# Three groups' projection weights kept whole in float32, and their loads and the cache gathers moved to the beginning of an adapter and paged-attention kernel

## The chip, the cores and the metric

One Trainium2 chip, all 8 of its cores, one sequence of the batch on each. Nothing is exchanged between cores. The metric is the device time of the slowest core, in microseconds (us). TensorE is PE in the profile, its weight loads PEld, VectorE DVE, ScalarE ACT, GpSimd POOL, SyncE SP.

## The reference, cut to what matters

```python
# one sequence: x is 128 x 512
x = x + einsum('ij,kj->ik', x, weight[adapter_id])       # weight 512 x 512, y = this sum
q = rope(rmsnorm(y @ Wq.T, q_norm_w))                    # 32 heads of 128
k = rope(rmsnorm(y @ Wk.T, k_norm_w)); v = y @ Wv.T      # 8 heads of 128
k_all = concat(k_cache[pages], k); v_all = concat(v_cache[pages], v)   # 512 cached + 128 new keys
probs = softmax(q @ k_all.T * SCALE, masked beyond cache_seqlens)
out = y + (probs @ v_all) @ Wo.T
```

Four query heads share one key and value head. Such a set is a group, and there are 8 groups.

## The kernel before, in words

**How a product is made.** Most products run on PE in the type fp32r. To come near float32, each operand is split: ACT copies it to fp32r (its high part, `w_hi`, `yT_hi`, ...), DVE or POOL subtracts that copy from the whole (its low part, `w_lo`, `yT_lo`, ...), and PE adds three products: high by low, high by high, low by high (`project`, lines 1176 to 1182). A few products are plain float32: the adapter's (line 1118), a product with the identity that adds x (line 1111) and all transposes ("turns"), which are products with the identity.

**Steps.** `run_steps` goes through steps n = -1 to 8, and each engine has its own hand-written order within a step. Step n computes the scores of group n, the projections of group n + 1 (called m) and the values and output product of group n - 1 (called p). Steps -1 and 0 are the head of the kernel and have orders of their own (`first_rotations` on DVE, `first_scores` on all engines).

**Weights.** `w_raw` has two slots, each for one group's weights of queries (`QW` = 512 columns) and of keys and values (`KVW` = 256 columns), four chunks (`HC`) of 128 rows each. `wkv_high` and `wq_high` on ACT and `wkv_low` and `wq_low` on DVE and POOL split them. A projection is `project_kv(m)` (256 columns) and `project_q(m, 0)` and `project_q(m, 1)` (256 columns each): four chunks by three products each. `load_w(g)` on SP waits until the slot's last user has been split.

**The order of the loads at the beginning.** SP loads `ints` and x, waits for the first part of the gathered adapter weights, and loads the second half of group 0's query weights (line 344). POOL's queue gathers the adapter's weights in two parts (line 386), loads the rest of group 0's weights (lines 470 and 471) and gathers the first part of the paged cache (4 gathers, line 473). The second part of the cache (4 gathers, twice as wide) and the transposed keys (`gather_kt`, 4 gathers) are spread over steps -1 to 2, between POOL's other work. SP's `load_w(1)` waits for the first half of group 0's query weights, `load_w(2)` for group 1's key and value weights to land; then come `load_wo(0)` and `load_wo(1)`, the output weights.

**Idle products.** `warm_up(k, bank)` issues k products of a constant tile on PE whose result nobody reads: 5 and 3 at the start, 14 after x (`WARM_AFTER_X`), 3 ahead of the first scores and 5 ahead of the second group's (`WARM_BEFORE_SCORES`).

**Ends of waits named below.** Scores of group 0 wait for `y_kept` (a turned copy of y, kept for the final sum, made through the bank of the scores). `shift` on DVE subtracts the mask and finds the row's extreme after both `scored` and `q_rstd_done` (POOL's power, line 445). `normalise` on POOL multiplies the rows by 1/sum, and `turn_probs(p, 0)` waits for all four heads of it.

```python
for g in range(3, GROUPS + 3):
    if g - 3 >= 2:
        load_wo(g - 3)          # waits for out_done >= g - 4
    ...
    if g < GROUPS:
        load_w(g)
```

Of the kernel before, what the change touches and what calls it, by code (L numbers as in the profile page):

```python
# [83 lines left out]
def adapter_paged_attention(nc, x_t, ints, adapter_w_t, qkv_w_t, out_w_t, q_norm_w, k_norm_w, kv_cache0, kv_cache1, kt_cache,  # L84
                            inv_freq, kt_turned, out):
    with ExitStack() as ctx:
# [52 lines left out]
        def wq_pieces(g):  # L139

            columns = [slice(j * HPP * DIM, (j + 1) * HPP * DIM) for j in range(2)] if g == 0 else [slice(0, QW)]
            return [(c, part) for part in columns for c in range(HC)]

        def wq_before(g):
            return sum(len(wq_pieces(i)) for i in range(g))

        def wq_dve(g):

            return WQ_DVE_FIRST[g] if g < len(WQ_DVE_FIRST) else WQ_DVE

        def wq_dve_before(g):
            return sum(wq_dve(i) for i in range(g))

        def wq_pool_before(g):
            return wq_before(g) - wq_dve_before(g)
# [91 lines left out]
        wkv_first_loaded = sem("wkv_first_loaded")  # L247
        wq_first_loaded = sem("wq_first_loaded")
# [16 lines left out]
        yT_done = sem("yT_done")  # L265
# [55 lines left out]
        def _(sp):  # L321
            def load_w(g):
                s = g % 2
                if g >= 2:

                    sp.wait_ge(wkv_lo_done, WKV_PIECES * (g - 1))
                    sp.wait_ge(wq_lo_dve, wq_dve_before(g - 1))
                    if wq_pool_before(g - 1):
                        sp.wait_ge(wq_lo_pool, wq_pool_before(g - 1))
# [42 lines left out]
        def _(pool):  # L372
# [33 lines left out]
            def wq_low(g, i):  # L406
                c, columns = wq_pieces(g)[i]
                pool.wait_ge(wq_hi_done, wq_before(g) + i + 1)
                pool.tensor_tensor(w_lo[:, c, columns], w_raw[:, g % 2, c, columns], w_hi[:, c, columns].bitcast(F32),  # L409
# [146 lines left out]
        def _(act):  # L556
# [153 lines left out]
            def step(n, cur, prev, nxt):  # L710
# [14 lines left out]
                if cur:  # L725
                    exponent(n, 0)
# [735 lines left out]
```

## Time and profile before

| What | Value |
|---|---|
| median of 3 runs | 177.16 us (177.05 to 177.32) |
| span of the profiled execution, slowest core | 176.1 us |
| what lies around the span | 177.16 - 176.1 = 1.06 us |
| spans of the eight cores | 174.3 to 176.1 us |
| busy share of the span | PE 92%, DVE 85%, POOL 79%, ACT 70% |
| moved by DMA | 29.03 MB, mean 165 GB/s |
| of the chain that ended last | PE 43%, DVE 34%, DMA 11%, issue 5% |

The span is the time from a core's first to its last instruction. An engine is busy while one of its instructions runs, whether or not the end waits for it. The chain is read backwards from the last instruction: at each step it goes to what released that instruction. A product's duration includes the time that it spends in the pipeline, so the rate of PE is read from the distance between the starts of neighbouring products.

### The profile page before, as it was taken

The numbers are of one execution on the slowest core, as the hardware profiler recorded it, in microseconds if no ns is written. First come the engines' busy times: TensorE is split into PE (matmuls) and PEld (weight loads), VectorE is DVE, ScalarE is ACT, GpSimd is POOL, SyncE is SP. The second block draws the span as 40 slices with busy tenths as digits, with TensorE's granted clock in tenths as the row PEclk, the third lists the DMA queues.
The fourth block names the chain that finished last, engine by engine and source line by source line (L and its number), as shares of the span: only waits on it lengthen the run. The fifth ranks groups of instructions, "written<-read, shape, count | busy, mean of one in ns | idle before, by whom it ended". The sixth has DMA issues, their size and how long they took to land.

```text
span 176.1 us, 3050 instructions; the slowest of 8 cores (174.3 to 176.1 us)
## 1 busy us (share of the span) xinstructions
PE 161.6 (92%) x999; PEld 137.9 (78%) x999; DVE 149.4 (85%) x319; ACT 123.4 (70%) x328; POOL 139.6 (79%) x151
## 2 busy tenths in 40 slices
PE   6999399698699799999999999999999999999992
PEld 2468388586577698888998899889987998997891
DVE  3736198997999989999999999999999996788741
ACT  2227179578868486879797879787978785786550
POOL 6860058869999899999999999999999999994050
PEclk9999969999999999999999999999999999999999
DMA  2799958999969226538999455505002400150001
GB/s 59 212 233 289 318 150 233 295 314 338 371 187 330 81 30 269 182 118 229 250 319 309 121 208 164 197 13 225 4 0 32 208 6 0 15 223 0 4 0 60
DMA packets 12517, 29.03 MB, mean 165 GB/s; under 512 B 852, under 2 KB 5206, under 8 KB 11478
## 3 DMA queue, kind: packets, MB, share of 16 engines
q1 hardware_dynamic: 10704, 22.55, 40.4%
q0 software_dynamic: 1792, 6.29, 12.1%
q8 instruction: 8, 0.13, 0.3%
q14 instruction: 7, 0.06, 0.2%
q10 hardware_dynamic: 6, 0.00, 0.0%
HBM read 27.53 MB, written 1.31 MB: 164 GB/s over the span
## 4 chain that ended last, share of the span: by engine, by line
PE 43%; DVE 34%; DMA 11%; issue 5%; POOL 3%; ACT 2%; DVEq 0%; POOLq 0%
DMA w_raw<-qkv_w_t 7%; DVE probs L864 5%; DVE pT_lo L876 5%; DVE w_lo L846 4%; DVE w_lo L840 4%; DVE wo_lo L851 4%; DMA probs<-adapter_w_t,adapter_at 3%; PE ps_late L1179 3%; PE ps_scores L1163 3%; PE ps_early L1217 3%; PE ps_late L1181 3%; PE ps_late L1180 3%; DVE kT_lo L942 3%; PE ps_early L1244 3%; PE ps_out L1284 3%
## 5 line engine op out<-in xcount | busy, mean ns | idle before, releaser
L420 POOL TENSOR_SCALAR probs<-probs,row_inv 128x640 f32<-128x640 f32 x32 | 36.5, 1143 | 2.2 <-DVE row_inv L872 2.0
L593 ACT ACTIVATE probs<-probs,lowest 128x640 f32<-128x640 f32 x32 | 26.6, 833 | 10.3 <-DVE lowest L864 10.3
L1179 PE MATMUL ps_late<-w_lo,yT_hi 128*128 128x256 f32 x88 | 26.0, 296 | 2.7 <-DVE w_lo L840 2.2
L864 DVE CUSTOM_DVE_ANT_0 probs<-ps_scores,mask,rstd 128x640 f32<-128x640 f32 x28 | 24.5, 875 | 3.8 <-PE ps_scores L1163 2.8
L414 POOL TENSOR_TENSOR wo_lo<-wo_raw,wo_hi 128x512 fp32r<-128x512 f32 x16 | 20.7, 1302 | 8.7 <-ACT wo_hi L588 8.7
L1180 PE MATMUL ps_late<-w_hi,yT_hi 128*128 128x256 f32 x88 | 24.9, 283 | 0.0
L1181 PE MATMUL ps_late<-w_hi,yT_lo 128*128 128x256 f32 x88 | 24.8, 282 | 0.0
L570 ACT ACTIVATE w_hi<-w_raw 128x512 fp32r<-128x512 f32 (+1 forms) x36 | 18.7, 584 | 4.1 <-DMA w_raw<-qkv_w_t 4.1
L840 DVE TENSOR_TENSOR w_lo<-w_raw,w_hi 128x512 fp32r<-128x512 f32 (+1 forms) x24 | 17.8, 787 | 3.7 <-ACT w_hi L570 3.7
L588 ACT ACTIVATE wo_hi<-wo_raw 128x512 fp32r<-128x512 f32 x32 | 19.0, 632 | 2.8 <-PE ps_out L1288 2.8
L851 DVE TENSOR_TENSOR wo_lo<-wo_raw,wo_hi 128x512 fp32r<-128x512 f32 x16 | 19.7, 1242 | 1.2 <-ACT wo_hi L588 1.2
L1179 PEld LDWEIGHTS ps_late<-w_lo,yT_hi 128*128 128x128 f32 x88 | 16.7, 190 | 4.8 <-DVE w_lo L840 3.1
L846 DVE TENSOR_TENSOR w_lo<-w_raw,w_hi 128x512 fp32r<-128x512 f32 x16 | 15.5, 968 | 4.2 <-ACT w_hi L581 4.0
L409 POOL TENSOR_TENSOR w_lo<-w_raw,w_hi 128x512 fp32r<-128x512 f32 x12 | 17.1, 1440 | 0.1
L1181 PEld LDWEIGHTS ps_late<-w_hi,yT_lo 128*128 128x128 f32 x88 | 16.8, 191 | 0.0
L1180 PEld LDWEIGHTS ps_late<-w_hi,yT_hi 128*128 128x128 f32 x88 | 16.8, 191 | 0.0
L876 DVE TENSOR_TENSOR pT_lo<-ps_early,pT_hi 128x512 fp32r<-128x512 f32 x22 | 15.1, 686 | 1.4 <-ACT pT_hi L601 1.1
L442 POOL TENSOR_SCALAR mean_sq<-sum_sq 128x1 f32<-128x1 f32 (+1 forms) x16 | 5.3, 333 | 12.9 <-ACT squares L612 10.1
L601 ACT ACTIVATE pT_hi<-ps_early 128x512 fp32r<-128x512 f32 x22 | 13.1, 595 | 2.6 <-PE ps_early L1217 2.6
L445 POOL TENSOR_TENSOR rstd<-mean_sq,minus_half 128x1 f32<-128x1 f32 (+1 forms) x16 | 13.5, 844 | 1.3
L438 POOL TENSOR_TENSOR roped<-term_a,term_b 128x128 f32<-128x128 f32 (+2 forms) x16 | 13.2, 822 | 1.7 <-DVE term_b L898 1.0
L1150 PE MATMUL ps_scores<-kT_hi,qT_hi 128*128 128x320 f32 x56 | 14.5, 339 | 0.0
(177 smaller groups left out, 475.8 us busy)
## 6 DMA issues: line engine op xcount, KB each, us to landing
wo_raw<-out_w_t SPq DMA_DIRECT2D x8, 1024.0 KB, 6.0
w_raw<-qkv_w_t SPq DMA_DIRECT2D x7, 1024.0 KB, 11.1
w_raw<-qkv_w_t SPq DMA_DIRECT2D x8, 512.0 KB, 9.2
w_raw<-qkv_w_t POOLq DMA_DIRECT2D x2, 512.0 KB, 8.5
kt_turned<-kt_raw SPq DMA_DIRECT2D x1, 1024.0 KB, 4.6
probs<-x_t SPq DMA_DIRECT2D x1, 256.0 KB, 4.0
out<-out_sb SPq DMA_DIRECT2D x2, 128.0 KB, 1.8
kv_raw<-kv_cache,kv_at POOLq DMA_INDIRECT x8, 8.9
```

Source lines behind the costliest of these rows:

```text
L414: pool.tensor_tensor(wo_lo[:, h, :], wo_raw[:, g % 2, h, :], wo_hi[:, h, :].bitcast(F32), ALU.subtract).then_inc(wo_lo_pool, 1)
L420: pool.tensor_scalar(row, row, row_inv[:, n % 2, h:h + 1], 1.0, ALU.mult, ALU.mult).then_inc(normed, 1)
L588: act.activation(wo_hi[:, h, :], wo_raw[:, g % 2, h, :], ACT.Copy).then_inc(wo_hi_done, 1)
L593: act.activation(row, row, ACT.Exp, bias=lowest[:, n % 2, h:h + 1], scale=-1.0, accum_out=row_sum[:, n % 2, h:h + 1]).then_inc(exp_done, 1)
L840: dve.tensor_tensor(w_lo[:, c, columns], w_raw[:, g % 2, c, columns], w_hi[:, c, columns].bitcast(F32), ALU.subtract).then_inc(wq_lo_dve, 1)
L846: dve.tensor_tensor(w_lo[:, piece, QW:], w_raw[:, g % 2, piece, QW:], w_hi[:, piece, QW:].bitcast(F32), ALU.subtract).then_inc(wkv_lo_done, 1)
L851: dve.tensor_tensor(wo_lo[:, h, :], wo_raw[:, g % 2, h, :], wo_hi[:, h, :].bitcast(F32), ALU.subtract).then_inc(wo_lo_dve, 1)
L864: dve.tensor_tensor_reduce(probs[:, s, h, :].rearrange("p (j k) -> p j k", j=2), score_banks(n, h)[:, :, 0:KHALF], mask[:, :].rearrange("p ...
L876: dve.tensor_tensor(pT_lo[:, c, :], turn_bank(p, c), pT_hi[:, c, :].bitcast(F32), ALU.subtract).then_inc(pT_lo_done, 1)
L1179: pe.matmul(psum, yT_hi[:, c, :], w_lo[:, c, columns], start=(c == 0), stop=False)
L1180: pe.matmul(psum, yT_hi[:, c, :], w_hi[:, c, columns], start=False, stop=False)
L1181: last = pe.matmul(psum, yT_lo[:, c, :], w_hi[:, c, columns], start=False, stop=(c == HC - 1))
```

## The change

Groups 0 to 2 (`NATIVE = 3`) are no longer split: PE multiplies `yT` by `w_raw` in float32, one product a chunk instead of three. Groups 3 to 7 are projected as before. y is copied out of PSUM once by ACT and once by DVE, half each (`yT_act`, `yT_dve`), and `yT_hi` and `yT_lo` are made from that copy. SP issues the loads of groups 0 and 1 and the first output weights without any wait; `load_w(2)` to `load_w(4)` wait for the query projections of the group that used the slot (`q_done`). All 8 cache gathers follow the adapter's on POOL's queue ahead of its other work; the gathers of transposed keys lie in steps 0 and 1, two each. Idle products: 4 ahead of the adapter's first part and 2 ahead of its second, in place of the 14; none ahead of the scores. In steps -1 and 0 the engines' orders are rewritten; `turn_y` uses the bank `ps_pv`, and scores(0, 0) no longer waits for `y_kept`.

```diff
@@ sync @@
-            sp.wait_ge(adapter_loaded[0], 16)
-            sp.dma_start(w_raw[:, 0, :, QW // 2:QW], qkv_w_t[0, :, :, QW // 2:QW]).then_inc(wq_loaded[0], 16)
-
-            sp.wait_ge(wq_first_loaded, 16)
+            load_w(0)
             load_w(1)
-            sp.wait_ge(wkv_loaded[1], 16)
+            load_wo(0)
             load_w(2)
-            load_wo(0)
             load_wo(1)
@@ load_w @@
-                if g >= 2:
-                    sp.wait_ge(wkv_lo_done, WKV_PIECES * (g - 1))
+                if 2 <= g < NATIVE + 2:
+                    sp.wait_ge(q_done, Q_PIECES * (g - 1))
+                elif g >= NATIVE + 2:
+                    sp.wait_ge(wkv_lo_done, WKV_PIECES * (g - 1 - NATIVE))
@@ gpsimd @@
-            pool.dma_start(w_raw[:, 0, :, QW:], qkv_w_t[0, :, :, QW:]).then_inc(wkv_first_loaded, 16)
-            pool.dma_start(w_raw[:, 0, :, 0:QW // 2], qkv_w_t[0, :, :, 0:QW // 2]).then_inc(wq_first_loaded, 16)
             pool.wait_ge(kv_at_done, 1)
             gather_kv(0, range(CC))
+            gather_kv(1, range(CC))
+            def first_rotations():
+                inverse_rms_k(0)
+                cached_v_high(0)
+                inverse_rms_q(0)
+                rope_sum_q(0, 1)
+                cached_v_low(0)
@@ first_scores, POOL @@
                 normalise(0, 1)
                 rope_sum_q(1, 0)
-                gather_kv(1, range(2, 3))
+                gather_kt(0, 0)
+                inverse_rms_q(1)
                 rope_sum_q(1, 1)
-                inverse_rms_q(1)
                 normalise(0, 2)
                 normalise(0, 3)
-                gather_kv(1, range(3, CC))
-                for c in range(wq_dve(2), HC):
-                    wq_low(2, c)
+                gather_kt(0, 1)
@@ scalar @@
-            for i in range(2):
-                wkv_high(0, i)
-                act.wait_ge(l0_done, i + 1)
-                half = yT_hi[:, i * HC // 2:(i + 1) * HC // 2, :].rearrange("p c s -> p (c s)")
-                act.activation(half, ps_l0[i][:, 0:Y_HALF], ACT.Copy).then_inc(yT_hi_done, 1)
-            for i in range(2 * HC - 2):
-                wq_high(0, i)
+            act.wait_ge(l0_done, 1)
+            act.activation(yT[:, 0:HC // 2, :]..., ps_l0[0][:, 0:Y_HALF], ACT.Copy).then_inc(yT_act, 1)
+            act.wait_ge(yT_act, 1)
+            act.wait_ge(yT_dve, 1)
+            act.activation(yT_hi..., yT..., ACT.Copy).then_inc(yT_hi_done, 1)
@@ first_scores, DVE @@
                 shift(0, 0)
-                for c in range(wq_dve(1)):
-                    wq_low(1, c)
+                queries_low(0, 1)
+                shift(0, 1)
                 invert(0, 0)
...
-                wkv_low(2, 0)
-                invert(0, 3)
-                wkv_low(2, 1)
@@ tensor @@
+            def project_whole(m, psum, columns, done):
+                for c in range(HC):
+                    if m == 0 and c == 0:
+                        pe.wait_ge(yT_act, 1)
+                    if m == 0 and c == HC // 2:
+                        pe.wait_ge(yT_dve, 1)
+                    last = pe.matmul(psum, yT[:, c, :], w_raw[:, m % 2, c, columns], start=(c == 0), stop=(c == HC - 1))
+                last.then_inc(done, 1)
@@ first_scores, PE @@
                 scores(0, 0)
                 scores(0, 1)
+                turn_queries(0, 1)
                 project_kv(1)
                 scores(0, 2)
                 project_q(1, 0)
                 scores(0, 3)
+                turn_cached_keys(1)
                 project_q(1, 1)
-                turn_cached_keys(1)
                 turn_new_keys(1)
                 turn_queries(1, 0)
-                pe.wait_ge(shifted, QPG - 1)
-                warm_up(WARM_BEFORE_SCORES[1], ps_scores[:, 0, :])
-                turn_queries(1, 1)
+            def first_rotations():
+                project_kv(0)
+                project_q(0, 0)
+                turn_cached_keys(0)
+                project_q(0, 1)
+                turn_y()
+                turn_new_keys(0)
+                turn_queries(0, 0)
@@ constants @@
-WQ_DVE_FIRST = (2 * HC, HC - 1, HC - 1)
+NATIVE = 3
 WQ_DVE = 2
-KT_GATHERS = {1: (1, 1, 0, 1), 2: (1,)}
+KT_GATHERS = {0: (1, 1), 1: (1, 1)}
-WARM_BEFORE_ROWS, WARM_BEFORE_X, WARM_AFTER_X, WARM_BEFORE_SCORES = 5, 3, 14, (3, 5)
+WARM_BEFORE_ROWS, WARM_BEFORE_X, WARM_BEFORE_ADAPTER = 5, 3, (4, 2)
```

## Rows read from the trace of the kernel before

**Rows 1.** The spans of the cores: us, mean granted TensorE clock.
```profile
core 4: 176.1 us, clock 0.990
```

**Rows 2.** Windows of the slowest core: us, busy us by engine (instructions), granted clock, DMA.
```profile
0.50:22.00 21.50, 17.48 (x84) 11.07 (x84) 9.99 (x39) 7.00 (x16) 9.11 (x15) 1.00 0.83 227
22.00:27.00 5.00, 4.71 (x24) 4.48 (x25) 4.60 (x14) 3.98 (x20) 2.86 (x6) 0.66 0.52 147
27.00:41.50 14.50, 12.21 (x81) 9.77 (x78) 13.73 (x31) 10.66 (x32) 11.89 (x14) 1.00 0.99 297
35.00:50.00 15.00, 12.54 (x86) 10.51 (x86) 13.75 (x33) 11.41 (x36) 12.77 (x14) 1.00 0.99 336
41.50:63.60 22.10, 18.91 (x120) 16.14 (x119) 20.89 (x41) 16.86 (x44) 20.63 (x22) 1.00 0.69 230
63.60:82.00 18.40, 17.97 (x117) 15.92 (x117) 17.82 (x34) 14.89 (x40) 17.64 (x19) 1.00 0.53 177
82.00:99.80 17.80, 17.62 (x118) 15.92 (x116) 17.46 (x35) 15.35 (x41) 16.84 (x17) 1.00 0.87 262
```

**Rows 3.** The chain that ended last, first 30 us: start us, us, what.
```profile
3.02 5.72 DMA probs<-adapter_w_t,adapter_at
8.77 12.51 DMA w_raw<-qkv_w_t
```

**Rows 4.** PE in order of time: start us, us, engine, line, operation, operands [idle before].
```profile
6.32 1.91 PE L1111 MATMUL ps_scores<-probs,ident 128*128 128x256 f32 x4
11.87 3.73 PE L1118 MATMUL ps_scores<-probs 128*128 128x128 f32 x32
18.72 0.28 PE L1179 MATMUL ps_late<-w_lo,yT_hi 128*128 128x256 f32 x1
18.84 0.28 PE L1180 MATMUL ps_late<-w_hi,yT_hi 128*128 128x256 f32 x1
24.25 0.41 PE L1180 MATMUL ps_out<-w_hi,yT_hi 128*128 128x256 f32 x1
24.46 0.41 PE L1181 MATMUL ps_out<-w_hi,yT_lo 128*128 128x256 f32 x1
27.95 0.53 PE L1150 MATMUL ps_scores<-kT_hi,qT_hi 128*128 128x320 f32 x2
41.49 0.53 PE L1150 MATMUL ps_scores<-kT_hi,qT_hi 128*128 128x320 f32 x2
53.45 0.40 PE L1237 MATMUL ps_early<-pT_hi,vc_lo 128*128 128x512 f32 x1
53.68 0.40 PE L1238 MATMUL ps_early<-pT_hi,vc_hi 128*128 128x512 f32 x1
```

**Rows 5.** DMA issues at 4.54, 34.99 and 35.59 us: KB each, us from issue to landing.
```profile
probs<-adapter_w_t,adapter_at POOLq DMA_INDIRECT x1, 7.2
...
w_raw<-qkv_w_t SPq DMA_DIRECT2D x1, 1024.0 KB, 14.0
w_raw<-qkv_w_t SPq DMA_DIRECT2D x1, 512.0 KB, 11.6
```

**Rows 6.** ACT and POOL by line and form: count | busy us, mean ns | idle before.
```profile
L606 ACT ACTIVATE squares<-ps_late 128x128 bf16<-128x128 f32 x28 | 7.3, 267 | 4.7 <-PE ps_late L1181 4.7
...
L643 ACT ACTIVATE qT_hi<-ps_late 128x256 fp32r<-128x256 f32 x2 | 0.8, 390 | 0.0
...
L445 POOL TENSOR_TENSOR rstd<-mean_sq,minus_half 128x4 f32<-128x4 f32 x8 | 8.6, 1078 | 0.7
...
L438 POOL TENSOR_TENSOR roped<-term_a,term_b 128x256 f32<-128x256 f32 x3 | 2.2, 733 | 0.7 <-DVE term_b L898 0.6
```

**Rows 7.** DVE and ACT in order of time, steps 1 and 2.
```profile
44.54 3.80 DVE L840 TENSOR_TENSOR w_lo<-w_raw,w_hi 128x512 fp32r<-128x512 f32 x3
...
65.46 3.62 DVE L851 TENSOR_TENSOR wo_lo<-wo_raw,wo_hi 128x512 fp32r<-128x512 f32 x1
...
52.45 0.62 ACT L581 ACTIVATE w_hi<-w_raw 128x512 fp32r<-128x512 f32 x1
```

More of the change, by code:

```diff
@@ L137, in turn_bank @@
             return ps_turn[c % 2]
-        def wq_pieces(g):
-            columns = [slice(j * HPP * DIM, (j + 1) * HPP * DIM) for j in range(2)] if g == 0 else [slice(0, QW)]
-            return [(c, part) for part in columns for c in range(HC)]
         def wq_before(g):
-            return sum(len(wq_pieces(i)) for i in range(g))
-        def wq_dve(g):
-            return WQ_DVE_FIRST[g] if g < len(WQ_DVE_FIRST) else WQ_DVE
+            return HC * (g - NATIVE)
         def wq_dve_before(g):
-            return sum(wq_dve(i) for i in range(g))
+            return WQ_DVE * (g - NATIVE)
         def wq_pool_before(g):
-            return wq_before(g) - wq_dve_before(g)
+            return (HC - WQ_DVE) * (g - NATIVE)
         yT = sb("yT", [P, HC, SEQ])
@@ L540, in step @@
                     normalise(n, 3)
-                if m == 0:
-                    rope_sum_q(0, 1)
-                    gather_kv(1, range(0, 2))
-                    cached_v_low(0)
-                    for c in range(wq_dve(1), HC):
-                        wq_low(1, c)
                 if cur:
                     gather_kt(n, 1 + WO_POOL)
-                if 1 < m + 1 < GROUPS:
+                if m + 1 < GROUPS:
                     for c in range(WQ_DVE, HC):
@@ L643, in queries_high @@
                 act.activation(qT_hi[:, a:b, :].rearrange("p h s -> p (h s)"), bank_q, ACT.Copy).then_inc(qT_hi_done, 1)
+            def first_rotations():
+                square_k(0)
+                square_q(0, 0)
+                cached_keys_high(0)
+                square_q(0, 1)
+                new_keys_high(0)
+                queries_high(0, 0)
+                keep_y()
             def first_scores():
-                for c in range(1, HC):
-                    wq_high(1, c)
+                queries_high(0, 1)
                 exponent(0, 0)
+                exponent(0, 1)
                 square_k(1)
-                for j in range(WKV_PIECES):
-                    wkv_high(2, j)
-                exponent(0, 1)
+                exponent(0, 2)
                 square_q(1, 0)
-                exponent(0, 2)
+                exponent(0, 3)
+                cached_keys_high(1)
                 square_q(1, 1)
-                keys_high(1)
+                new_keys_high(1)
                 queries_high(1, 0)
-                exponent(0, 3)
-                queries_high(1, 1)
-                for c in range(HC):
-                    wq_high(2, c)
             def outputs_high(p):
@@ L678, in _ @@
             act.activation(exp_ahead[:, :], rest[:, 0:1], ACT.Exp)
-            for i in range(2):
-                wkv_high(0, i)
-                act.wait_ge(l0_done, i + 1)
-                half = yT_hi[:, i * HC // 2:(i + 1) * HC // 2, :].rearrange("p c s -> p (c s)")
-                act.activation(half, ps_l0[i][:, 0:Y_HALF], ACT.Copy).then_inc(yT_hi_done, 1)
-            for i in range(2 * HC - 2):
-                wq_high(0, i)
+            act.wait_ge(l0_done, 1)
+            act.activation(yT[:, 0:HC // 2, :].rearrange("p c s -> p (c s)"), ps_l0[0][:, 0:Y_HALF], ACT.Copy).then_inc(yT_act, 1)
+            act.wait_ge(yT_act, 1)
+            act.wait_ge(yT_dve, 1)
+            act.activation(yT_hi[:, :, :].rearrange("p c s -> p (c s)"), yT[:, :, :].rearrange("p c s -> p (c s)"), ACT.Copy
+                           ).then_inc(yT_hi_done, 1)
             def last_scores():
@@ L728, in step @@
                     square_k(m)
-                if m == 0:
-                    for i in range(2 * HC - 2, 2 * HC):
-                        wq_high(0, i)
                 if prev:
@@ L1040, in step @@
                     queries_low(1, 1)
-                    for c in range(wq_dve(2)):
-                        wq_low(2, c)
                 if prev:
@@ L1135, in scores_high @@
                     pe.wait_ge(qT_hi_done, q_turns(n) + first_heads(n).index(h) + 1)
-                if n == 0 and h == 0:
+                if n == 0 and h == 1:
                     pe.wait_ge(y_kept, 1)
+                elif n == 0 and h == 0:
+                    pass
                 elif n in (0, LAST) and h > 0:
```

173 lines of the change are left out of this document (82 added, 91 removed).

## The prediction, made before the changed kernel was run

> **What bounds the kernel now.** I read the cores first: the slowest spans 176.1 us at a granted clock of 0.990, so the page can stand for the chip [rows 1]. The windows by stage come next. From step 2 on the length of a step is that of PE: 17.62 busy of 17.80 us [rows 2]. The early stages are looser. Step 1 takes 22.1 us with DVE busy for 20.89 and POOL for 20.63 of it, step 0 lasts 13.5 us from the first scores of group 0 to those of group 1 (27.95 to 41.49), and ahead of that lies a head of 28 us [rows 2, 4]. The chain tells what the head waits for: 5.72 us for the adapter's first part and then 12.51 us for one load, the second half of group 0's query weights, which SP issues only once the adapter's part has landed, at 8.77 [rows 3]. After it come the split on ACT and DVE and the products, the last at 24.46 and at a granted clock of 0.66 in that window, after the pause of PE [rows 2, 4]. In step 1 three splits of weights alone take DVE 3.80 us [rows 7]. So a change to the head is read on its serial path. What it does in steps 0 and 1 is read from PE's queue, and steps 3 to 8 should not change.
>
> **The float32 product.** A float32 product leaves two rows: line 1118 has 16 products and 32 rows, 3.73 us, 0.117 us each, for 128 columns. fp32r rows of 256 columns start 0.12 apart (18.72, 18.84), those of 512 columns 0.23 apart (53.45, 53.68) [rows 4]. A float32 row of 128 columns thus takes as long as an fp32r row of 256, and one of 256 columns should take the 0.23 us of an fp32r row of 512. A group has 12 products: 24 rows at 0.23 are 5.5 us, against 36 at 0.12, 4.3 us. PE pays 1.2 us more for each of three groups. The lower bound is twice the 0.117, the same. The upper one is line 1111, same type and shape, 4 rows in 1.91 us, 0.48 us each [rows 4]: 11.5 us a group. It ran at the very start of PE's work, and line 1118, of the same type, ran at half that per column later, so I take 0.23 and keep 0.48 for a rival.
>
> **The head.** Call E the end of the adapter's products, before 11.87 + 3.73 = 15.6. The adapter's second part landed at 4.54 + 7.2 = 11.74, and the 14 idle products just covered that [rows 4, 5]. Now 4 and 2 idle products stand there, so the products of the first part can run while the second lands. But SP has by then put group 0's and 1's weights and the first output weights (4.2 MB) beside it. Bounds of the landing: 11.74 as before, or behind all that. If the adapter gets half of the 227 GB/s of the first 22 us [rows 2], its 1.05 MB take 9.2 us from the end of the first issue (about 4.2), 13.4. I take 12.8. The last 16 rows take 1.9 and their end 0.2: E = 14.9. Group 0's weights (1.57 MB) with x (0.26) and the adapter are 2.9 MB, 12.7 us at 227 GB/s from 2.3 on, in time at 15.0 for key and value products that start at E + 0.1 and query products two us later. The copies of y lie beside PE's own last products.
>
> The Trainium skill (DMA: Bandwidth & Descriptors, Queues, rings and completion order) says that each DMA engine takes turns between its queue rows packet by packet. By that rule the adapter's rows of 4 KB would lose at most as many packets of 1 to 4 KB to SP's queue and land at or before the 13.4 of equal shares, E about 15.5 at most. The trace agrees as far as it goes: SP's load of 8.77 took 12.51 us beside POOL's gathers, so neither queue shut the other out [rows 3].
>
> From E on PE runs: keys and values 1.9, half the queries 1.9, cached keys' turns 0.4, the other half 1.9, to E + 6.2. Behind that lie ACT's four squares (some 0.23 apart, about 0.9) and the copies of the turned keys and queries (0.2 and 0.39) [rows 6], so the first scores start at E + 8.0; y's turns lie under the squares. The 3 idle products are gone and so is the split. That is 22.9 against 27.95: 5.0 us less.
>
> **Step 0.** PE's order, with 0.15 a score row (between 0.12 and 0.23 by columns), 0.88 a head: two heads, to E + 9.8; the turn of the second query half waits for POOL, whose mean and power (0.2 + 1.08) and sum (0.73) follow the squares [rows 6], to E + 10.0; then 0.2, 1.9, 0.9, 1.9, 0.9, 0.4, 1.9 and turns 0.3, to E + 18.4; then squares and copies again 1.2: the first scores of group 1 at E + 19.6 = 34.5, against 41.49. DVE keeps four shifts and the rotations, about 8 us, and is off the path, as its splits of groups 1 and 2 are gone. The eight gathers now issued together end at about 16 on POOL, which idled then and is wanted at E + 2.9. Their cost is hidden; were POOL's first use earlier, it would be late by the rest.
>
> **Steps 1 and 2.** A plain step is 17.8. Step 1 has 1.2 more for float32 products and 0.7 for cached keys and a second query bank. POOL's power and second rope sum of group 1 stand ahead of two normalisations: squares at E + 19.0, power at 20.3, sum at 21.1, while PE wants to turn those queries at 20.5: 0.6 of waiting, which the value products of group 0 and their DVE work inherit. Step 1: 20.3, against 22.1. Removed there are three splits of group 2 on DVE, 3.80 us, and POOL's one. Step 2 loses a gather beside which a split of DVE took 3.62 us [rows 7]; its 18.4 should approach 17.8 plus 0.4 for cached keys: 0.3 less.
>
> The Trainium skill (SBUF — State Buffer, Who interferes with whom) has DVE and GpSimd share one port pair under an exclusive lock. If that is what stretches DVE's splits, 1.27 us each at 44.54, their removal frees POOL as well. It would be worth another few tenths in step 1, and the sum above does without it.
>
> **The loads behind it.** DMA is full between 27 and 50 us, 297 to 336 GB/s at a share of 0.99 [rows 2]. Up to group 1's weights both queues have moved x 0.26, adapter 1.05, weights 3.15, cache 3.15: 7.6 MB, 25.4 us at 300 GB/s from 2.3, 27.7. PE wants group 1's query weights at E + 13.1 = 28.0. Up to group 3's weights it is 13.9 MB, 48.6. Issued at 33.1 and under load for 11.6 and 14.0 us [rows 5] they land at 44.7 and 47.7; ACT's first split of them began 52.45 - 41.49 = 11.0 us into step 1 [rows 4, 7]; less 1 us for what DVE no longer does it wants them at 34.5 + 9.9 = 44.4, and the query weights some 4.4 later. Both are met on the edge. I add 0.5.
>
> **Sum.** Start of step 1: -7.0. Step 1: -1.8. Step 2: -0.3. Loads: +0.5. The span becomes 176.1 - 8.6 = 167.5. The profiled span lies 1.06 us below the median of the runs, which gives **168.6 us**. Faster or slower by over 0.2% is about what a measurement of this kernel can tell from no change.
>
> **Rivals.**
> *Transfers bind the head.* The total of bytes up to group 3 is the same as before while the steps ask for them 7 us sooner, and nothing can be issued to make DMA faster than full. At 250 GB/s, between the 227 and the 297 [rows 2], group 1's weights land at 32.7, 4.7 us late, and the rest is then no later: 168.6 - 0.5 + 4.7 = 172.8. For it speaks the low 227 of the start, against it that part of the start lacked any work to move. Chance 0.17.
> *PE at its lower clock through the head.* Between the adapter's parts PE may pause, and after a pause of 3 us it ran products 0.21 apart in place of 0.12 (24.25, 24.46) [rows 4]. If 16 rows of the adapter and 8 of the keys and values run so: 16 x 0.1 + 8 x 0.2 = 3.2, 171.8. The pause should be under 1 us. Chance 0.10.
> *The adapter lands behind SP's loads* (the other side). If SP's queue is served first, x and 4.2 MB precede the adapter's 1.05: 5.5 MB at 227 to 290 GB/s end at 21.3 to 26.5, E is 8.5 to 13.7 later, and the time 177.1 to 182.3. It decides from a landing at 21.3 on. Against it: SP's load did not hold up POOL's gathers [rows 3]. Chance 0.05.
> *The float32 row costs 0.48.* 72 rows by 0.25 more is 18 us, and 8.5 are won: about 186 where PE binds throughout. It decides from 0.35 us a row. Chance 0.03.
> *The forecast* itself, 165 to 171, has 0.65.
>
> Faster is then 0.65 + 0.17 + 0.10 and a little of the rest, 0.92; slower 0.07. The low end of the range is a landing as before (-1.1), no late loads (-0.5), step 1 without its 0.6 and some more (-1.8): 165. The high end takes in late transfers: 173.4.
>
> **What would show it.** The chain's 12.51 us on group 0's query weights is gone; line 1118 ends at about 15; the float32 rows of 256 columns start 0.23 apart; first scores at 23 and 34.5; step 1 about 20 us; from step 3 on rows as before. I am wrong if the adapter's products start past 14, if ACT, DVE or PE wait for DMA in the first 50 us by over a microsecond, or if the float32 rows lie 0.4 apart.

## The result, and the profile after

The changed kernel takes 173.02 us (median of 4 runs, 172.65 to 173.40) against 177.24 for the kernel before (4 runs, 177.05 to 177.38): ratio 0.976, interval 0.974 to 0.978. It is faster by 4.2 us. The forecast was 8.6 us less and 168.6; the direction and the outer range held, the size came to just under half. In some executions one half of the chip ran at a lower clock throughout; the times, ranges and ratios below leave these out, and where too few others are left I give the median span of cores 4 to 7, the other half (kernel before: 175.2 in its profiled execution, 174.4 to 175.1 where it ran beside the kernels below; changed kernel: 170.6).

First the cores of the changed kernel (span, mean granted clock), as in [rows 1].

```profile
core 0: 170.9 us, clock 0.970
core 2: 169.2 us, clock 0.988
core 5: 170.6 us, clock 0.990
```

Then its windows on core 0, the slowest, with the columns of [rows 2].

```profile
0.50:22.00 21.50, 16.15 (x61) 11.12 (x62) 6.78 (x32) 4.18 (x7) 11.15 (x17) 0.84 0.89 265
...
13.30:17.00 3.70, 3.62 (x17) 3.56 (x18) 0.00 (x0) 0.00 (x0) 2.17 (x3) 0.50 1.01 340
...
39.40:59.40 20.00, 20.00 (x107) 17.84 (x108) 16.15 (x37) 14.51 (x40) 18.06 (x21) 0.92 0.70 211
59.40:76.60 17.20, 17.20 (x118) 15.96 (x117) 16.38 (x35) 14.73 (x40) 16.10 (x16) 1.00 0.60 176
```

The chain that ended last answers to [rows 3]. The 12.51 us on group 0's query weights is gone, and the adapter's 5.72 has become 9.71.

```profile
3.54 9.71 DMA probs<-adapter_w_t,adapter_at
13.26 0.12 issue
13.38 3.78 PE ps_scores L1078 x16
17.16 0.85 PE ps_early L1058 x2
18.01 2.27 PE ps_scores L1078 x16
20.28 3.46 PE ps_late L1146 x16
```

PE in order of time answers to [rows 4] (L1058 idle products, L1078 the adapter's, L1146 the new float32 products, L1113 scores).

```profile
8.77 1.03 PE L1058 MATMUL ps_early<-warm 128*128 128x512 bf16 x4
13.38 3.78 PE L1078 MATMUL ps_scores<-probs 128*128 128x128 f32 x16 [3.58 <-DMA probs<-adapter_w_t,adapter_at]
...
20.12 3.62 PE L1146 MATMUL ps_late<-w_raw,yT 128*128 128x256 f32 x16
...
27.23 0.53 PE L1113 MATMUL ps_scores<-kT_hi,qT_hi 128*128 128x320 f32 x2 [0.56 <-ACT qT_hi L616]
```

Three things are to be seen. PE stands still for 3.58 us until the adapter is there. The clock granted in the next window is 0.50, the lower of its two levels (1.2 GHz, where full is 2.4), and 16 rows take 3.78 us, 0.24 each, where 32 took 3.73 before. And the float32 rows of 256 columns are 0.22 apart (3.46 for 16).

The first scores of groups 0, 1, 2 and 3 start at 27.23, 39.40, 59.39 and 76.59 on this core. Before they started at 27.95, 41.49, 63.44 and 81.86. Of the 5.3 us by then, 0.7 is from the head, 1.4 from step 0, 2.0 from step 1 and 1.2 from step 2. From there to the end it is 94.2 us before and 94.3 after. On the other cores of the changed kernel group 0's scores start at 24.9 to 26.9.

Last, the DMA queues: packets, MB and share of 16 engines (q0 is POOL's, q1 is SP's). The kernel after, core 0, from 0 to 8.8 us:

```profile
q1 hardware_dynamic: 1137, 1.45, 70.1%
```

and from 8.8 to 13.3 us:

```profile
q0 software_dynamic: 211, 0.80, 57.7%
q1 hardware_dynamic: 327, 0.51, 37.9%
```

POOL issued the adapter's gather at 3.54, and in the first window its queue has no row at all. By then SP had issued x, group 0's weights and group 1's key and value weights (2.4 MB). About 1.6 MB of SP's, nearly as much as x and group 0's weights (1.8), had moved before the first packet of POOL's at about 9.3. The kernel before shows the same with the queues exchanged. This is its 8.8 to 13.5 us, the time right after SP's issue at 8.77:

```profile
q0 software_dynamic: 311, 1.12, 98.3%
```

SP's load moved nothing for 4.7 us while POOL's queue moved 238 GB/s. These 4.7 us are over a third of its 12.51 us of [rows 3].

### The profile page after: what moved, and what is told of

Its sections match the earlier page's. It is cut to its first block, busy times and chain, and to the rows that moved or that the text cites. A ratio compares the mean times of both kernels' runs of the same rounds, so it can differ in the third digit from the quotient of the medians.

```text
span 170.9 us, 2891 instructions; the slowest of 8 cores (169.2 to 170.9 us)
## 1 busy us (share of the span) xinstructions
PE 158.5 (93%) x947; PEld 138.5 (81%) x947; DVE 133.1 (78%) x299; ACT 113.4 (66%) x304; POOL 132.6 (78%) x147
## 4 chain that ended last, share of the span: by engine, by line
PE 61%; DVE 22%; DMA 7%; ACT 6%; issue 2%; DVEq 0%
DMA probs<-adapter_w_t,adapter_at 6%; PE ps_late L1146 5%; DVE probs L832 4%; PE ps_scores L1126 4%; PE ps_early L1200 4%; PE ps_late L1152 4%; DVE w_lo L814 4%; PE ps_scores L1113 4%; PE ps_scores L1078 4%; PE ps_late L1154 3%; PE ps_late L1153 3%; DVE pT_lo L844 3%; PE ps_scores L1118 3%; PE ps_turn L1200 3%; PE ps_early L1220 3%; PE ps_early L1227 3%
## 5 line engine op out<-in xcount | busy, mean ns | idle before, releaser
L401 POOL TENSOR_TENSOR wo_lo<-wo_raw,wo_hi 128x512 fp32r<-128x512 f32 x16 | 20.7, 1300 | 10.4 <-ACT wo_hi L566 10.4
L819 DVE TENSOR_TENSOR wo_lo<-wo_raw,wo_hi 128x512 fp32r<-128x512 f32 x16 | 16.8, 1061 | 1.2 <-ACT wo_hi L566 1.2
L1113 PE MATMUL ps_scores<-kT_hi,qT_hi 128*128 128x320 f32 x56 | 15.0, 349 | 2.7 <-ACT qT_hi L616 2.7
L1152 PE MATMUL ps_late<-w_lo,yT_hi 128*128 128x256 f32 x60 | 17.3, 288 | 0.0
L1153 PE MATMUL ps_late<-w_hi,yT_hi 128*128 128x256 f32 x60 | 17.0, 283 | 0.0
L1154 PE MATMUL ps_late<-w_hi,yT_lo 128*128 128x256 f32 x60 | 17.0, 283 | 0.0
L1126 PE MATMUL ps_scores<-kT_hi,qT_lo 128*128 128x320 f32 x56 | 13.3, 320 | 0.6 <-DVE qT_lo L916 0.6
L432 POOL TENSOR_TENSOR rstd<-mean_sq,minus_half 128x1 f32<-128x1 f32 (+1 forms) x16 | 12.8, 798 | 1.3
L1146 PE MATMUL ps_late<-w_raw,yT 128*128 128x256 f32 x56 | 13.7, 392 | 0.0
L1118 PE MATMUL ps_scores<-kT_lo,qT_hi 128*128 128x320 f32 x56 | 13.4, 322 | 0.0
L1200 PE MATMUL ps_early<-ident,probs 128*128 128x128 f32 x88 | 13.3, 274 | 0.0
L1220 PE MATMUL ps_early<-pT_hi,vc_lo 128*128 128x512 f32 (+1 forms) x32 | 13.2, 412 | 0.0
L1267 PE MATMUL ps_out<-wo_lo,oT_hi 128*128 128x512 f32 x32 | 13.1, 410 | 0.0
```

The source lines that it names most:

```text
L401: pool.tensor_tensor(wo_lo[:, h, :], wo_raw[:, g % 2, h, :], wo_hi[:, h, :].bitcast(F32), ALU.subtract).then_inc(wo_lo_pool, 1)
L1113: pe.matmul(banks[:, j, 0:KHALF], qT_hi[:, h, :], kT_hi[:, keys[j]], start=True, stop=False)
L1126: last = pe.matmul(banks[:, j, 0:KHALF], qT_lo[:, h, :], kT_hi[:, keys[j]], start=False, stop=True)
L1146: last = pe.matmul(psum, yT[:, c, :], w_raw[:, m % 2, c, columns], start=(c == 0), stop=(c == HC - 1))
L1152: pe.matmul(psum, yT_hi[:, c, :], w_lo[:, c, columns], start=(c == 0), stop=False)
L1153: pe.matmul(psum, yT_hi[:, c, :], w_hi[:, c, columns], start=False, stop=False)
```

## The experiments

The theory after the result: the adapter lands late since what the other queue was given first goes first, and PE's pause then costs its clock. Rivals: SP's later loads crowd the adapter out; float32 or the early gathers cost more than forecast.

**SP held until the adapter has landed, or until PE has spread the rows.**

```
+            sp.wait_ge(adapter_loaded[0], 16)      # e1;  e2: sp.wait_ge(rows_spread, 1)
             load_w(0)
             load_w(1)
```

> The changed kernel, with one wait more: SP issues no weight load before the adapter's first part has landed. Theory Q (the adapter's gathers stand behind what SP has already put into the DMA engines' queues): the first part lands at 8.5 to 9 us as in the kernel before, not at 13.3, and the first scores of group 0 come 2 to 5 us earlier unless group 0's weights, 1.57 MB issued only at 8.8, are now the late ones (landing at about 16 to 18, so first scores at 24 to 26 against 27.2): 170 to 172 us. Rival C (PE's low clock during the adapter's products is the whole cost): the landing moves but PE still runs those products at 0.22 us a row, the time changes by under 1 us. Rival D (the cores simply share full memory bandwidth, whoever issues first): the first part still lands after 12 us.

> The changed kernel, with SP's weight loads held until the small product that spreads the rows is done (about 5 us), that is until both of the adapter's gathers have been issued. Theory Q: the adapter starts to move at about 5, then takes turns with SP's packets; first part at 8.5 to 10, second at 11.5 to 13.5, group 0's weights at 14 to 16; the end of the adapter's products falls from 20.3 to 15 to 16.5 and the time to 168 to 170 us. Rival C: under 1 us of change, as the clock stays low. Rival D: the second part lands at 16 as now, no change.

Measured 180.5 (178.42 to 180.95, ratio 1.012, 1.008 to 1.017) and 179.21 (178.61 to 179.79, ratio 1.009, 1.006 to 1.012). The start of the chain of the first, on core 1:

```profile
2.93 5.59 DMA probs<-adapter_w_t,adapter_at
8.52 0.02 issue
8.54 0.62 SPq L322
9.16 0.04 issue
9.20 17.59 DMA w_raw<-qkv_w_t
```

With SP empty the adapter takes 5.6 us, so 4 of its 9.7 are the wait for SP's loads. But group 0's weights, now behind POOL's gathers, take 17.6 us and land at 26.8; in the second they land at 24.0. The adapter is early as expected, but both times missed by 8 us or more: here whichever queue came second paid.

**Twenty, ten and sixteen idle products.**

```
-WARM_BEFORE_ROWS, WARM_BEFORE_X, WARM_BEFORE_ADAPTER = 5, 3, (4, 2)
+WARM_BEFORE_ROWS, WARM_BEFORE_X, WARM_BEFORE_ADAPTER = 5, 3, (20, 2)    # f1: (10, 2), h3: (16, 2)
```

> The changed kernel with 20 idle products in place of 4 ahead of the adapter's first part, so that PE is busy until it lands at 13.3. Rival C: the 16 rows of the first part take 1.9 us instead of 3.5 and those of the second start when it lands; the end of the adapter's products moves from 20.3 to 18 on the slowest core, time 171 us or less by 2. Theory Q alone: the landing stays at 13.3 (16 or so for the second part), the gain is at most what the clock costs, 1 to 2 us, and the rest of the 5.4 us by which the prediction missed stays.

> The changed kernel with 10 idle products in place of 4 ahead of the adapter's first part. With 20 of them PE kept its full clock but on three cores the idle products themselves ended only at 14.8 to 15.4, past the landing at 13.3. Theory Q + C (late landing and low clock are two separate losses): with 10 the adapter's first products start at 13.3 to 13.5 on all cores and run at 0.117 a row, the second part's follow, products end at 17.2 to 17.6 against 18.7 to 20.3, first scores at 24.3 to 24.8; time 171.0 to 171.8. Rival (the clock needs all 20): rows of the first part at 0.2 again, time 172.5 to 173.

> The changed kernel with 16 idle products ahead of the adapter's first part in place of 4, nothing else. Theory: PE waits under 1 us for the part, runs its rows 0.12 apart on every core, and the time is 172.0 to 172.8, 0.3 to 1 us below the changed kernel. Rival: what they save in the head is lost to group 0's weights, as with 10 of them: within 0.3 us of 173.0.

Measured: twenty 172.56 (172.24 to 172.97, ratio 0.971, 0.966 to 0.976), ten 173.11 (173.01 to 174.39, ratio 0.976, 0.973 to 0.978), sixteen 172.8 (171.80 to 173.75, ratio 0.972, 0.967 to 0.978). With each of them every core ran the adapter's rows 0.12 apart. Core 0 of the kernel with sixteen:

```profile
9.14 4.45 PE L1058 MATMUL ps_early<-warm 128*128 128x512 bf16 x16
14.10 2.05 PE L1078 MATMUL ps_scores<-probs 128*128 128x128 f32 x16 [0.51 <-DMA probs<-adapter_w_t,adapter_at]
...
25.32 0.53 PE L1113 MATMUL ps_scores<-kT_hi,qT_hi 128*128 128x320 f32 x2 [0.56 <-ACT qT_hi L616]
```

The first scores come 1.9 us earlier than on that core of the changed kernel. Spans of cores 4 to 7 are 169.5, 169.9 and 170.0 against 170.6. So the clock costs 0.6 to 1.1 us of span; the medians lie from 0.5 below to 0.1 above 173.02, within what the intervals tell. Twenty came out as its second alternative had it (a gain of at most 1 to 2 us), sixteen at the edge of its range and of its rival's, and ten, expected at 171.0 to 171.8, missed. With ten, on cores 2 and 3 the adapter's products ended at 17.8 and 16.8, and then PE stood 2.1 and 2.9 us ahead of group 0's products. The profile puts this wait down to the copies of y, which on both cores started only at 19.2 to 19.5. It was no wait for the key and value weights, which on core 2 had landed at 7.8. What held the copies the profile does not show, and it stays open.

**The kernel before with SP's loads at the beginning**, POOL's two direct loads moved to SP, all else as it was.

```
-            sp.wait_ge(adapter_loaded[0], 16)
...
-            sp.wait_ge(wq_first_loaded, 16)
+            sp.dma_start(w_raw[:, 0, :, QW:], qkv_w_t[0, :, :, QW:]).then_inc(wkv_first_loaded, 16)
+            sp.dma_start(w_raw[:, 0, :, 0:QW // 2], qkv_w_t[0, :, :, 0:QW // 2]).then_inc(wq_first_loaded, 16)
...
             load_w(1)
+            load_wo(0)
```

> The kernel before, with nothing changed but the loads: SP issues all of group 0's and 1's weights and the first output weights without a wait, POOL's two direct loads are gone. Theory Q: the adapter's first part lands near 13.3 in place of 8.7 here too, the adapter's products end at 19 to 20 in place of 15.6, while the 21.3 us wait for query weights is gone; first scores at 28 to 29 (27.95 before), time 176 to 179 us. Rival C: with the 14 idle products the adapter's products run at 0.117 and end by 17, time 174 to 175. Rival D: as Q for the landing, but then the total of bytes decides and the later loads are earlier by 2 us or more.

Ratio 0.994 (0.989 to 0.999), times 176.33 to 177.55, as expected. In its profile, here core 1, the adapter takes at least as long as in the changed kernel:

```profile
2.88 11.06 DMA probs<-adapter_w_t,adapter_at
```

Its first scores start at 24.7 to 26.3, those of the changed kernel at 24.9 to 27.2 (expected were 28 to 29: its 14 idle products bridge the wait, and the adapter's products end at 16.3 to 17.8). So up to the first scores the changed kernel has nothing that the early loads alone don't give. Group 1's scores start at 38.1 to 40.6 against 37.1 to 39.4; steps 1 and 2 keep 22.0 and 18.4 us. The early loads alone thus give up to 2.4 us at the start of step 1 and 1 us of time, and the late adapter is theirs. What the changed kernel has beyond that comes from step 0 (12.2 us against 13.4 to 14.3) and steps 1 and 2.

**SP's order graded, and the gathers late.** Ten and two idle products in all four. In f2, f3 and h4 SP issues group 0's key and value weights first and the rest behind PE's product of the rows. In f3, f4 and h4 the second four cache gathers go back to steps -1 and 0 and the keys' gathers to steps 1 and 2 (h4: all to POOL's step 1). So f4 has the late gathers alone.

```
-            load_w(0)
+            sp.dma_start(w_raw[:, 0, :, QW:], qkv_w_t[0, :, :, QW:]).then_inc(wkv_loaded[0], 16)
+            sp.wait_ge(rows_spread, 1)
+            sp.dma_start(w_raw[:, 0, :, 0:QW], qkv_w_t[0, :, :, 0:QW]).then_inc(wq_loaded[0], 16)
...
-KT_GATHERS = {0: (1, 1), 1: (1, 1)}
+KT_GATHERS = {1: (1, 1, 0, 1), 2: (1,)}      # f3, f4;  h4: {1: (1, 1, 1, 1)}
...                                           # the cache gathers' new places left out
```

> Ten idle products, and SP issues only group 0's key and value weights (0.5 MB) ahead of the adapter; its query weights, group 1's and the output weights wait until the rows are spread (about 5 to 6 us). Theory Q: what stands in SP's queue when the adapter is issued sets how long it waits: with 0.8 MB in place of 1.45 the adapter starts to move at 6 to 7, not 9.3, first part at 9.5 to 10.5, second at 12.5 to 13.5. But a load issued behind a full POOL queue waits just as long, so group 0's query weights land at 17 to 20: products of the adapter end at 14 to 15.5, first scores at 24 to 26, time within 1 us of the ten-product kernel. Rival D (bandwidth is simply shared): landings of the adapter as in the ten-product kernel, 13.3, same time.

> As the kernel with key and value weights first, and the second half of the cache gathers (2 MB) back in steps -1 and 0 as in the kernel before, the gathers of transposed keys back in steps 1 and 2. Theory Q + G (the gathers at the beginning take turns packet by packet with the weights and hold up group 0's query weights): these weights land 2 to 4 us earlier than with all gathers at the beginning, first scores at 22 to 24, time 169.5 to 171 unless POOL's gathers in step 0 cost what they save. Rival (gathers at the beginning are free): same landings and time as with them.

> Ten idle products and only the gathers moved back, SP's loads as in the changed kernel. Theory: group 0's weights are not on the path in the changed kernel (the wait is for the adapter), so the head does not move: first scores as in the ten-product kernel; POOL's gathers in steps 0 and 1 stand between ropes and normalisations again and cost 0.5 to 1.5 us by the start of step 2: 171.5 to 173. Rival G (the gathers at the beginning delay the first 30 us): 0.5 us or more faster than the ten-product kernel.

> f3_first_kv_hold_late_gathers with all four gathers of the keys in step 1 in place of three in step 1 and one in step 2. If the gather in step 2 is what lengthens it, step 2 is 17.2 in place of 18.4 us and the time is 0.5 to 1.2 us below that kernel's; if another transfer or the rest of the late gathers does it, step 2 stays at 18 or more and the time is the same within 0.3.

Measured: f2 175.08 (ratio 0.985, 0.983 to 0.986), f3 173.1 (0.974, 0.970 to 0.977), f4 174.07 (0.980, 0.978 to 0.983), h4 172.97 (0.971, 0.966 to 0.976). The queues of f2, core 4, 0 to 8.8 us:

```profile
q1 hardware_dynamic: 816, 0.79, 43.2%
q0 software_dynamic: 147, 0.57, 20.8%
```

and of e1, core 1, where SP had issued x alone until 8.5:

```profile
q0 software_dynamic: 247, 0.93, 31.2%
q1 hardware_dynamic: 288, 0.27, 21.3%
```

With 1.45, 0.79 and 0.27 MB of SP's moved by 8.8 us, POOL's queue has moved 0, 0.57 and 0.93 MB. The adapter lands 10.4, 6.9 and 5.2 us after its issue (medians on core 5). In f2 PE then waits 2.1 to 3.5 us, on cores 4 to 7 for group 0's query weights, on cores 0 to 3 for the copy of y, as above with ten. Late gathers (f3) leave 0 to 1.9 of it, for the weights, and group 1's scores start at 35.6 to 37.6. Yet f3 is no faster than the changed kernel: its time is the same and the span of cores 4 to 7 only 1.1 us less (169.5). Three missed: f2 was expected within 1 us of the kernel with ten, f3 at 169.5 to 171, f4 at 171.5 to 173. h4 came out as its second alternative, within 0.3 of f3 with step 2 at 18 or more.

What f3 wins is largely given back in step 2, which takes 18.4 us there, as in f4 and before, and 17.2 in the changed kernel. DVE and POOL in it in f3, core 4:

```profile
58.23 3.56 DVE L821 TENSOR_TENSOR wo_lo<-wo_raw,wo_hi 128x512 fp32r<-128x512 f32 x1
```

```profile
57.57 1.11 POOL L392 DMA_INDIRECT kt_raw<-kt_cache,kv_at  x1 [0.16 <-issue]
58.71 2.53 POOL L398 TENSOR_TENSOR w_lo<-w_raw,w_hi 128x512 fp32r<-128x512 f32 x2
```

in f4, core 4:

```profile
59.08 1.12 POOL L390 DMA_INDIRECT kt_raw<-kt_cache,kv_at  x1 [0.17 <-issue]
59.39 0.69 DVE L819 TENSOR_TENSOR wo_lo<-wo_raw,wo_hi 128x512 fp32r<-128x512 f32 x1
```

and in the changed kernel, core 0, with no gather there:

```profile
61.41 1.32 DVE L819 TENSOR_TENSOR wo_lo<-wo_raw,wo_hi 128x512 fp32r<-128x512 f32 x1
```

The first row is the one that took 3.62 before [rows 7]. It isn't the gather that stretches it: in f4 the same split ran beside a gather in 0.69. In f3 it ends 0.55 us after POOL's two splits behind the gather. Nor does the stretch make the step long: on cores 4 to 7 of f4 the split is short, and step 2 is 18.4 all the same. What the long steps share is two gathers in POOL's queue within them, of 1.0 to 1.2 us each. In h4 one is still there. Its row stands in POOL's step 1, which reaches into PE's step 2, right ahead of POOL's splits, and PE waits for these (core 4):

```profile
58.83 1.12 POOL L392 DMA_INDIRECT kt_raw<-kt_cache,kv_at  x1 [0.17 <-issue]
...
62.58 0.39 PE L1154 MATMUL ps_late<-w_lo,yT_hi 128*128 128x256 f32 x1 [0.62 <-POOL w_lo L398]
```

So step 2 takes 17.2 us with none of these gathers in it, 18.1 to 18.8 with one and 18.4 to 18.8 with two, and h4 did not come to 17.2 since its edit took only one of the two away. How the two cost PE 1.2 us, of which its rows mostly show 0.3 to 0.5 as waits, is not shown.

**Only group 1's weights held**, until the adapter's first part is there, 8 and 2 idle products; with gathers early (g2) and late (g3).

```
             load_w(0)
+            sp.wait_ge(adapter_loaded[0], 16)
             load_w(1)
```

> The changed kernel with group 1's weights and all behind them held on SP until the adapter's first part is there (group 0's weights still go out at once), and with 8 and 2 idle products ahead of the adapter's parts in place of 4 and 2. Theory: 1.45 MB, about group 0's weights, pass before POOL's queue gets its first packet at about 9 us; from then on the adapter would have the engines nearly alone: first part at 10.8 to 11.8 us in place of 13.3, the end of the adapter's products at 16.0 to 17.5 in place of 17.9 to 20.3, first scores at 23.5 to 25, time 170.5 to 172. Rival: the loads that are issued at 11 wait behind POOL's gathers as SP's load did in the kernel before (about 5 us for the first packet, 12.5 us until it landed): group 1's weights land at 28 to 31 where PE asks for them at 27 to 31, and step 0 takes back what the head gains, time 172.5 to 174.

> The kernel of g2_hold_second_weights with the second half of the cache gathers (group 1's part and the keys' turns) back at their places in the steps as in the kernel before. If POOL's queue of gathers is what delays group 1's weights, they land 2 to 3 us earlier than in g2_hold_second_weights and the time is 0.5 to 2 us lower than there; if not, the two are within 0.5 us.

Cores 4 to 7: 169.7 and 170.2 us (kernel before, beside these two, 174.4; the ratio of g2 is 0.987, 0.973 to 1.000). The adapter's products started at 12.3 to 13.6, not at 10.8 to 11.8. Holding back what is issued later does next to nothing for it. What precedes it is what was issued ahead of it, x and group 0's weights: 1.42 MB of them had moved by 8.8 us on core 4, and of POOL's one packet. The rival that later loads crowd it out falls. g3 is within 0.5 of g2, its second alternative.

**The gathers behind group 0's first weights**, in the order of f2, with ten and with five idle products.

```
             gather_kv(0, range(CC))
+            pool.wait_ge(wkv_loaded[0], 16)
             gather_kv(1, range(CC))
```

> The changed kernel with 10 and 2 idle products, SP's order of f3_first_kv_hold_late_gathers (group 0's key and value weights, then a wait until PE has spread the rows, then the rest), and the second four cache gathers held on POOL until group 0's key and value weights are in (14 to 16 us), where POOL is idle; the keys' gathers stay where the changed kernel has them, none of them in step 2. Theory: f3_first_kv_hold_late_gathers reached the first scores of group 1 at 35.6 to 37.6 and gave 1.2 us back in step 2 beside a gather; here the head is as there (first scores 23.5 to 25.5, group 1 at 35.7 to 37.7) and step 2 is 17.2 and not 18.4: time 171.0 to 172.2. Rival: the four gathers hold group 1's weights or POOL's first mean and power up, group 1's scores come at 38 or later, time 173 or more.

> The kernel of h1_gathers_behind_first_weights with 5 idle products ahead of the adapter's first part in place of 10. If the ten hold the adapter's products back (they started at 10.8 to 12.6 where the landing was at about 10 us), the products start at 9.8 to 10.5 and the time is 0.3 to 1 us lower; if PE's clock then is at its lower level for them, or group 0's weights are what binds, it is the same within 0.5 or up to 1 us higher.

Measured 174.8 (ratio 0.982, 0.976 to 0.989) and 175.34 (0.985, 0.981 to 0.989). For h1 the theory's 171.0 to 172.2 missed and the time is the rival's, though not for its reason; h2 came out as its second alternative. The adapter's products start at 9.9 to 12.3 and end by 14.0 to 17.1, but then (h1, core 3):

```profile
20.40 3.78 PE L1149 MATMUL ps_late<-w_raw,yT 128*128 128x256 f32 x8 [3.72 <-DMA w_raw<-qkv_w_t]
...
28.49 0.53 PE L1116 MATMUL ps_scores<-kT_hi,qT_hi 128*128 128x320 f32 x2 [0.56 <-ACT qT_hi L619]
```

PE waits for group 0's query weights and runs the next products at half rate. Steps 1 and 2 are as in the changed kernel (17.2 for step 2), so the head alone loses it. In these orders an earlier adapter is paid for with later weights.

**Four and two whole groups.**

```
-NATIVE = 3
+NATIVE = 4                                          # g4: 2, the splits of group 2 at the end of step 0
-                if w and m > 0:
+                if w and m + 1 >= NATIVE:
```

> The changed kernel with a fourth group (group 3) multiplied whole in float32, so that ACT, DVE and POOL don't split its weights in step 2. Theory that the float32 rows cost PE what the row says (24 rows at 0.22 = 5.3 us in place of 36 at 0.12 = 4.3, so 1.0 to 1.2 us more) and that PE binds a step from step 2 on: step 2 is 1.0 to 1.2 longer, the time 174.0 to 174.2. Rival, that the splits of DVE and POOL stretched step 2 by about as much: within 0.4 us of 173.0.

> The changed kernel with only groups 0 and 1 multiplied whole: group 2's weights are split again, by ACT, DVE and POOL at the end of step 0, and its products take 36 rows. If the float32 product of group 2 costs PE 1.0 to 1.2 us and the splits found room, the time is 171.8 to 172.0. If the splits (two of keys and values and two of queries on DVE, about 1 us each) are late for the products of step 1, as the prediction held, step 1 starts or runs 1 to 3 us longer on them and the time is 173.5 to 175.

Cores 4 to 7: 170.5 and 175.8 (changed kernel 170.6; kernel before, beside these two, 174.4). Windows of steps 1 and 2 on core 4 with four whole groups,

```profile
38.46:57.65 19.19, 19.07 (x106) 16.38 (x107) 15.10 (x34) 11.93 (x34) 17.82 (x21) 1.00 0.78 233
57.65:75.74 18.09, 18.09 (x106) 16.14 (x104) 14.96 (x33) 14.37 (x39) 12.26 (x15) 1.00 0.77 232
```

with three, the changed kernel,

```profile
39.07:59.08 20.01, 20.01 (x106) 17.81 (x107) 16.14 (x37) 14.51 (x40) 18.55 (x21) 0.91 0.67 218
59.08:76.28 17.20, 17.20 (x117) 15.96 (x116) 16.38 (x35) 14.75 (x40) 16.11 (x16) 1.00 0.74 201
```

and with two:

```profile
39.46:63.62 24.16, 20.04 (x119) 17.43 (x119) 21.49 (x42) 17.27 (x46) 22.79 (x23) 0.93 0.61 181
```

The fourth group costs PE 0.9 us in step 2, where its products are, and gives 0.8 back in step 1, where its splits were: 37.28 against 37.21 for both steps on core 4, 37.3 to 38.8 against 37.2 to 37.9 on cores 4 to 7. The price of the float32 product is about as forecast (1.2), and the rival of no net change fits best. With two, step 1 takes 24.2 us with DVE busy for 21.5 and POOL for 22.8, and the span grows by 5.2, where 0.5 to 2 was expected. Here the splits of group 2 stand at the end of step 0; other places for them were not tried. So with this order of work group 2's whole weights keep step 1 short, and how much of the 5.2 is the splits' place is open.

## Why the prediction was wrong, step by step

- **What bounds the kernel:** right. The 12.51 us on group 0's query weights left the chain, and step 1 got shorter on DVE and POOL.
- **The float32 row:** right. 0.22 us for 256 columns against 0.23. The rival of 0.48 is out.
- **The adapter's landing: this step failed.** The prediction took the second part at 12.8 and the end of the products, E, at 14.9, on the ground that SP's load of 8.77 "took 12.51 us beside POOL's gathers, so neither queue shut the other out". The row was a total from issue to landing, and of the load that came second. Its packets, read by queue and window, show the first 4.7 us with none. The first part landed at 13.3, E was 20.3 on the slowest core and 17.8 to 20 on the others: 5.4 us late on the core that set the span. The other side of that reading was the rival given 0.05, though not in its strong form: about 1.6 MB of SP's preceded the adapter's first packet, not x and all 4.2 MB of loads. PE's 3.58 us of waiting for the adapter is also one of the prediction's own signs of being wrong (over a microsecond for DMA in the first 50).
- The Trainium skill (DMA: Bandwidth & Descriptors, Queues, rings and completion order) has each engine take turns between queues packet by packet, and the prediction put E at 15.5 at most by it. The trace agrees with the turns only once both queues move: 286 packets of POOL's against 290 of SP's from 13.3 to 17.0 us. It doesn't for the first 5 us of the queue that came second, where the measurement decides.
- **The pause of PE:** the rival was priced at 3.2 us with a chance of 0.10, and it happened with the late landing. Core 0 lost 2.3 us in the adapter's rows, and with the two idle products between them 2.5 against core 2, whose rows ran at 0.12 and whose E was 17.8. The rest of E's 5.4, 2.9 us, is the landing. The rival's other part, the keys' and values' rows at the lower clock, did not come: they are 0.22 apart. Kernels with more idle products won 0.6 to 1.1 us of the span of cores 4 to 7 back.
- **From E on:** 6.9 us to the first scores, forecast 8.0. Step 0: 12.2 us, forecast 11.6, and here the path missed. PE waits 2.15 us for the copy of group 1's queries on every core. The working had only squares and copies (1.2) behind the last products. The chain on core 0 has ACT's exponent of a head and its copy of the cached keys ahead of them:

```profile
36.78 0.92 ACT probs L571 x2
37.70 0.48 ACT kT_hi L607
38.18 0.52 ACT squares L584 x4
38.70 0.17 ACT kT_hi L611
38.87 0.28 ACT qT_hi L616
```

  The exponent in turn waited for DVE's shift, which the prediction had off the path. The two differences, -1.1 and +0.6, partly cancel.
- **Step 1:** 20.0 on core 0 and 20.6 on most others, forecast 20.3. The number is right in part by luck: its base, the plain step, was 0.9 too long (next point), and 0.6 to 1.3 us came in that it didn't have, the lower clock at the step's start on core 0 and a wait of 1.37 for DVE on core 5.
- **Step 2: mis-sized.** 1.2 less in place of 0.3. The working had floored it at a plain step of 17.8, read from a window of that length; the scores of groups 3 and 4 before start 16.9 us apart (81.86 and 98.72). With the 0.4 for cached keys that makes 17.3, and 17.2 was measured. Its reason, a gather beside which DVE's split took 3.62, holds for the gathers and not for the split: f4 has step 2 at 18.4 with a split of 0.69.
- **Loads behind it:** 0.5 was set aside. No wait of PE for a load shows between 27 and 60 us of the changed kernel, so 0. The rival of late transfers had 172.8, close to the time measured, but not for its reason: group 1's query weights landed at 28.7 on core 0, not at 32.7, and PE asked for them later than that.
- **Around the span: mis-sized.** The working added 1.06 us. All executions with a time and spans, of both kernels, have 1.74 to 1.87 between them (172.73 over 170.9). The profiled execution of before, span 176.1, was itself about 0.7 above what the median of 177.24 leaves (175.4). That is 0.8 of the miss.

In sum, on the slowest core: +5.4 (E), -1.1, +0.6, -0.3, -0.9 and -0.5 are +3.2 of span, where 170.9 less 167.5 is 3.4. With 0.8 around the span and 0.3 between this execution and the median, it is the 4.4 us between 168.6 and 173.0.

Could the forecast be had? In these sixteen kernels not. The best medians are 172.56 and 172.8 (twenty and sixteen idle products) and 172.97 (h4), where the kernel before took 177.8 beside them; their intervals overlap the changed kernel's, so none is shown to beat it. What stays open is an order in which both the adapter and group 0's weights arrive by 13 us. The two with x are 2.9 MB, 10 us at the 292 GB/s of 8.8 to 13.3.

## What to carry to other kernels

Here a load that was issued on one queue while over 1 MB stood ahead of it on the other moved nothing for some 5 us. So order the issues by first use, across queues too; holding a later one back freed next to nothing for one that was already behind. Read a long DMA row by queue and window before calling it shared bandwidth: a row of 12.5 us held 4.7 of standing still. And a DVE row that is long beside POOL's work is to be compared with the same row elsewhere before the neighbour is blamed: the gather was beside the short one too. Where idle products bridge a wait, count them again when the load behind them moves.

## What the hardware showed that was not expected

- A queue that started behind a loaded one moved nothing for 4.7 to 5.3 us, in either direction: SP's behind POOL's (8.77 to 13.5, core 4 before) and POOL's behind SP's (3.54 to 8.8, core 0 after). On the other cores it moved at most 0.11 MB in that time. Whether its packets stood ready, the traces don't show.
- A split on DVE that began just ahead of POOL's two splits (2.53 us) took 3.56 us and ended 0.55 after them; beside POOL's issue of a gather alone it took 0.69.
- The lower clock did not lengthen this step: on core 0 PE runs at 0.50 from 39.40 to 42.00 and step 1 takes 20.0 us; on core 5 it doesn't, waits 1.37 us for DVE later, and step 1 takes 20.6.
